# Strassen block products for gate and up, and one pass over the down weights, in the last feed-forward

### Which function is being tuned?

```python
def _L1_ffn_ref(x, gate_t, up_t, down_t, gate_s, up_s, down_s):
    x_flat = x.reshape(Bb * Ss, Hh)                       # 1024 x 512
    gate_w = gate_t.astype(jnp.float32) * gate_s[:, None] # 1792 x 512
    up_w = up_t.astype(jnp.float32) * up_s[:, None]       # 1792 x 512
    down_w = down_t.astype(jnp.float32) * down_s[:, None] # 512 x 1792
    gate_out = x_flat @ gate_w.T
    up_out = x_flat @ up_w.T
    hidden = jax.nn.silu(gate_out) * up_out
    out_flat = hidden @ down_w.T
    return out_flat.reshape(Bb, Ss, -1)
x = x + _L1_ffn_ref(_layernorm(x, axis=-1), ...)
```

### What does the change do?

The first pair of inner tiles is computed as before, for both token halves. For each of the other six pairs, the weight block (2 tiles x 2 halves of the width) times the token block (2 halves of the width x 2 halves of the tokens) is computed with Strassen's scheme in Winograd's form: seven block products in place of eight. GpSimd forms the weight sums s1 to s4, VectorE and GpSimd form the token sums once, VectorE puts the products together from three banks. The down weights are scaled by GpSimd ahead of their split and loaded once. The down product of the first token half collects in banks 4 to 7; that of the second half goes through bank 3 and is added to the residual for each pair. The diff, cut to its core:

```diff
+        token_sum = [xn[:, 0:2, :], xn[:, 2:4, :], parts.rearrange("p (d t) -> p d t", d=2), xn[:, 0:2, :]]
+        held = [[xn[:, 2 * w + n, :] for n in range(2)] for w in range(2)]
...
         @block.gpsimd
-            for tt in range(NT):
-                pool.wait_ge(f1_scaled, tt + 1)
-                pool.tensor_tensor(xres[:, tt, :], scaled[:, tt % 2, :], xres[:, tt, :], ALU.add).then_inc(f1_fin, 1)
+            def scale_dn(n):
...
+            def combine(w, i):
...
+                a11, a12, a21, a22 = [gu_f[:, r, w, CW * d:CW * d + CW] for r in range(2) for d in range(2)]
+                s1, s2, s3, s4 = [parts[:, CW * m:CW * m + CW] for m in range(4)]
+                pool.tensor_tensor(s1, a21, a22, ALU.add).then_inc(f1_parts, 1)
+                pool.tensor_tensor(s3, a11, a21, ALU.subtract).then_inc(f1_parts, 1)
...
+            def hidden_lo(i, m, r, h):
...
+                pool.tensor_tensor(hT[:, 1, i % 2 * 2 + r, cols], sg(r, h), hT[:, 0, i % 2 * 2 + r, cols],
+                                   ALU.subtract).then_inc(f1_hlo, 1)
...
         @block.scalar
+            def factors(w, i):
...
+                act.activation(fa[:, 0, w, 0:2, :].rearrange("p s c -> p (s c)"), gu_f[:, 0, w, :],
+                               ACT.Copy).then_inc(f1_fahi, 1)
+                act.activation(fa[:, 0, w, 2, :], gu_f[:, 1, w, CW:2 * CW], ACT.Copy).then_inc(f1_fahi, 1)
...
+                act.activation(fa[:, 0, w, 3:7, :].rearrange("p s c -> p (s c)"), parts,
+                               ACT.Copy).then_inc(f1_fahi, 1)
...
         @block.vector
+            def pair_(i):
+                for w in range(2):
...
+                    dve.tensor_tensor(c11, bank[1][:], u2, ALU.add).then_inc(f1_sum, 1)
+                    if w:
...
+                        hidden(4 * i, sg(0, 0), c11, sg(0, 0), f0)
...
+                    dve.tensor_tensor(u2, bank[2][:], u2, ALU.add).then_inc(f1_sum, 1)
+                    if w == 0:
+                        factors(1, i)
+                    added(i - 1, 2 * w)
...
+                    dve.tensor_tensor(u3, bank[0][:], u2, ALU.add).then_inc(f1_sum, 1)
...
+                    dve.tensor_tensor(c22, bank[1][:], u3, ALU.add).then_inc(f1_sum, 1)
+                    dve.tensor_tensor(u2, bank[1][:], u2, ALU.add).then_inc(f1_sum, 1)
...
+                    added(i - 1, 2 * w + 1)
...
+                    dve.tensor_tensor(c21, u3, bank[2][:], ALU.subtract).then_inc(f1_sum, 1)
...
+                    dve.tensor_tensor(c12, bank[0][:], u2, ALU.add).then_inc(f1_sum, 1)
...
         @block.tensor
-            for half in range(2):
-                n0 = FT * half
...
-                with pe.Fori(1, FT // 2) as i:
-                    gate_up(2 * i + n0, 0, half)
-                    down(2 * i + (n0 - 1), 1, False, False)
-                    gate_up(2 * i + (n0 + 1), 1, half)
-                    down(2 * i + n0, 0, False, False)
-                down(n0 + FT - 1, 1, False, True)
+            def block_product(w, factor, tokens, dst):
+
+                for d in range(2):
+                    done = product(bank[dst][:], hl(fa, w, factor, slice(d * P, d * P + P)),
+                                   [t[:, d] for t in tokens], d == 0, d == 1)
+                return done.then_inc(f1_p, 1)
...
+            def combined(w, i, ring):
...
+                block_product(w, 0, b11, 0)
+                block_product(w, 1, b21, 1)
...
+                block_product(w, 4, tmx[1], 2)
...
+                down_late(ring, 2 * w, 3)
+                pe.wait_ge(f1_p1, q + 1)
+                block_product(w, 5, tmx[2], 0)
+                pe.wait_ge(f1_sum, 7 * q + 1)
+                block_product(w, 3, tmx[0], 1)
+                pe.wait_ge(f1_added, 4 * i + (2 * w - 3))
+                down_late(ring, 2 * w + 1, 3)
...
+                pe.wait_ge(f1_sum, 7 * q + 2)
+                block_product(w, 2, tmx[3], 2)
+                pe.wait_ge(f1_sum, 7 * q + 3)
+                block_product(w, 6, b22, 0)
+
+            pe.wait_ge(ln_lo_done, 3 * NT + NT // 2)
+            plain(0, 0, 0)
+            folded_step(STEPS1 // UNROLL, 5)
+            ln_T(3, 2)
+            plain(1, 0, 0)
+            ln_T(3, 3)
+            plain(0, 1, 0)
+            plain(1, 1, 0)
+            pe.wait_ge(ln_lo_done, 4 * NT)
+            for r in range(2):
+                for w in range(2):
+                    plain(w, r, 1)
+            pe.wait_ge(a1.added, 2 * STEPS1)
+            for r in range(2):
+                pe.wait_ge(f1_hlo, r + 1)
+                pe.wait_ge(f1_dnsplit, r + 1)
+                down(0, r, r == 0, False)
+            combined(0, 1, 0)
+            combined(1, 1, 0)
+
+            def pair_(i, k):
+
+                ring = (k + 1) % 2 * 2
+                combined(0, i, ring)
+                down(ring, 0, False, False)
+                combined(1, i, ring)
+                down(ring, 1, False, False)
...
+            for q in range(4):
+                down_late(0, q, q)
```

More of the change, by code:

```diff
@@ L608, in _ @@
             folded_loads()
-            sp.dma_start(ds_bc[:], ds.partition_broadcast(P)).then_inc(ds_in, 16)
+            sp.dma_start(ds_bc[:], ds.partition_broadcast(P)).then_inc(const_in, 16)
             sp.wait_ge(a1.T, STEPS1 - 2)
             sp.wait_ge(a1.wo_split[0], KV1)
[L615 to L618, removed]
@@ L620, in load_dn, with load_gu @@
-            def load_dn(f, r, n):
-                wait(sp, f1_dnsplit, n)
-                sp.dma_start(dn_raw[:, r, :], downT[f]).then_inc(f1_dn_in[r], 16)
-            for half in range(2):
-                for r in range(2):
-                    load_gu(r, r, FT * half + r - 1)
-                    load_dn(r, r, FT * half + r - 1)
-                with sp.Fori(1, FT // 2) as i:
+            def load_gu(w, r, i):
+                if isinstance(i, int) and i == 1:
+                    sp.wait_ge(f1_fa, r + 1)
+                elif not isinstance(i, int):
+                    sp.wait_ge(f1_fa, 6 * i + (3 * w - 7))
+                sp.dma_start(gu_raw[:, r, w, :], (gateT, upT)[w][2 * i + r]).then_inc(f1_in[w][r], 16)
@@ new lines, in load_dn @@
+            def load_dn(n):
+                wait(sp, f1_dnsplit, n - 1)
+                sp.dma_start(dn_raw[:, n % 2, :], downT[n]).then_inc(f1_dn_in[n % 2], 16)
+            for r in range(2):
+                for w in range(2):
+                    load_gu(w, r, 0)
+            load_dn(0)
+            load_dn(1)
+            for w in range(2):
+                for r in range(2):
+                    load_gu(w, r, 1)
+            load_dn(2)
+            load_dn(3)
+            with sp.Fori(2, FT // 2) as i:
+                for w in range(2):
@@ new lines, in _ @@
+            combine(0, 1)
+            hidden_lo(0, 2, 0, 1)
+            hidden_lo(0, 3, 1, 1)
+            combine(1, 1)
+            scale_dn(2)
+            scale_dn(3)
+            for i in range(1, FT // 2):
+                if i + 1 < FT // 2:
+                    combine(0, i + 1)
+                if i > 1:
+                    scale_dn(2 * i)
+                    scale_dn(2 * i + 1)
+                if i + 1 < FT // 2:
+                    combine(1, i + 1)
+                hidden_lo(i, 0, 0, 0)
+                hidden_lo(i, 1, 1, 1)
+                hidden_lo(i, 2, 1, 0)
+                hidden_lo(i, 3, 0, 1)
@@ L1008, in hidden @@
[L1008 to L1042, removed]
@@ new lines, in to_float, with dn_float, split_dn @@
+            def to_float(w, i):
+                for r in range(2):
+                    act.wait_ge(f1_in[w][r], 16 * (i + 1))
+                act.activation(gu_f[:, :, w, :], gu_raw[:, :, w, :], ACT.Copy).then_inc(f1_float, 1)
+            def dn_float(n):
+                act.wait_ge(f1_dn_in[n % 2], 16 * (n // 2 + 1))
+                act.activation(dn_f[:, n % 2, :], dn_raw[:, n % 2, :], ACT.Copy).then_inc(f1_dn_float, 1)
+            def split_dn(n):
+                act.wait_ge(f1_dn_scaled, n + 1)
+                wait(act, f1_down, 12 * (n // 2 - 1))
+                act.activation(fdn[:, 0, n % 4, :], dn_f[:, n % 2, :], ACT.Copy).then_inc(f1_dnhi, 1)
@@ new lines, in silu, with hidden, plain_silu @@
+            def silu(n, dst, src, f):
+                act.activation(dst, src, ACT.Silu, scale=gs_sb[:, f:f + 1]).then_inc(f1_silu, 1)
+            def hidden(i, m, r, h):
+                act.wait_ge(f1_hid, 4 * i + m + 1)
+                wait(act, f1_down, 12 * (i - 1))
+                act.activation(hT[:, 0, i % 2 * 2 + r, 512 * h:512 * h + 512], sg(r, h), ACT.Copy).then_inc(f1_hhi, 1)
+            def plain_silu(m):
+                r, h = m % 2, m // 2
+                act.wait_ge(f1_p, 2 * m + 1)
+                silu(m, sg(r, h), bank[2 * r][:], r)
@@ new lines, in token_hi @@
+            def token_hi(m, dve_count, pool_count):
+                wait(act, t_dve, dve_count)
+                wait(act, t_pool, pool_count)
```

(230 more changed lines are left out.)

196 lines of the change are left out of this document (132 added, 64 removed).

### What did one profiled run look like?

The page is one execution under the profiler, slowest core; times in us unless marked ns, Lnnn a source line. Parts: engine busy times, 40 slices in busy tenths (PEclk is TensorE's granted clock), DMA queues, the critical chain, the costliest instruction groups (busy, mean ns, idle before and its releaser), DMA issues.

```text
span 1406.2 us, 25138 instructions
## 1 busy us (share of the span) xinstructions
PE 1351.0 (96%) x7480; PEld 1178.7 (84%) x7480; DVE 863.1 (61%) x1826; ACT 708.6 (50%) x1929; POOL 506.0 (36%) x797
## 2 busy tenths in 40 slices
PE   6978999999999999999999898999999989999998
PEld 6877888888888888888888687999999967888886
DVE  6434666666666666666666766777777785335333
ACT  5555545445455454454545325766766653333332
POOL 2103554455544545545444105555555310001001
PEclk9999999999999999999999999999999998999999
DMA  6683000121012111121000203222222012332331
GB/s 220 237 255 116 31 29 26 52 67 30 22 39 69 34 30 30 45 73 32 25 4 1 76 1 120 80 70 79 79 79 79 19 60 68 101 100 90 98 104 67
DMA packets 79910, 99.68 MB, mean 71 GB/s; under 512 B 15410, under 2 KB 46194, under 8 KB 79732
## 3 DMA queue, kind: packets, MB, share of 16 engines
q1 hardware_dynamic: 79860, 99.05, 22.6%
HBM read 82.18 MB, written 16.84 MB: 70 GB/s over the span
## 4 chain that ended last, share of the span: by engine, by line
PE 90%; DVE 3%; DMA 2%; ACT 2%; SPq 1%; issue 1%; POOL 0%; POOLq 0%; ACTq 0%; DVEq 0%
PE bank L1428 27%; PE bank L1430 26%; PE bank L1429 26%; PE bank L1540 6%; PE bank L1574 1%; PE bank L1575 1%; DMA vscr<-arena 1%; PE bank L1693 1%; PE bank L1467 1%; DVE xn L1098 1%; DVE xnT_lo L1105 1%; PE bank L1686 0%; DMA prob<-wk 0%; DVE arena L1067 0%; SPq L473 0%
## 5 line engine op out<-in xcount | busy, mean ns | idle before, releaser
L1428 PE MATMUL bank<-arena 128*128 128x320 f32 (+2 forms) x952 | 344.1, 361 | 12.0 <-POOL prob L698 5.4
L1430 PE MATMUL bank<-arena 128*128 128x320 f32 (+2 forms) x952 | 338.8, 356 | 0.0
L1429 PE MATMUL bank<-arena 128*128 128x320 f32 (+2 forms) x952 | 337.7, 355 | 0.0
L1166 DVE TENSOR_REDUCE negmax<-bank 128x1 f32<-128x320 f32 x256 | 125.6, 491 | 221.8 <-PE bank L1430 221.8
L879 ACT ACTIVATE arena<-bank 128x384 fp32r<-128x384 f32 x256 | 125.7, 491 | 247.1 <-PE bank L1540 246.8
L1428 PEld LDWEIGHTS bank<-arena 128*128 128x128 f32 x952 | 180.0, 189 | 46.0 <-issue 12.8
L1428 PE MATMUL bank<-xnT_hi,arena 128*128 128x512 f32 x512 | 212.1, 414 | 2.9 <-DVE xnT_lo L1105 2.9
L1429 PEld LDWEIGHTS bank<-arena 128*128 128x128 f32 x952 | 180.3, 189 | 32.2
L1430 PE MATMUL bank<-xnT_lo,arena 128*128 128x512 f32 x512 | 201.9, 394 | 0.0
L1429 PE MATMUL bank<-xnT_hi,arena 128*128 128x512 f32 x512 | 201.7, 394 | 0.0
L1430 PEld LDWEIGHTS bank<-arena 128*128 128x128 f32 x952 | 179.9, 189 | 23.5
(11 more groups left out here) (150 smaller groups left out, 2440.8 us busy)
## 6 DMA issues: line engine op xcount, KB each, us to landing
wo_raw<-wo SPq DMA_DIRECT2D x24, 512.0 KB, 3.6
wq_raw<-wq SPq DMA_DIRECT2D x32, 256.0 KB, 2.7
wq_raw<-wq1T SPq DMA_DIRECT2D x32, 256.0 KB, 2.7
prob<-gateT SPq DMA_DIRECT2D x28, 256.0 KB, 2.8
prob<-upT SPq DMA_DIRECT2D x28, 256.0 KB, 3.5
wo_raw<-downT SPq DMA_DIRECT2D x28, 256.0 KB, 2.6
vscr<-arena SPq DMA_DIRECT2D x24, 256.0 KB, 2.5
arena<-kscr SPq DMA_DIRECT2D x24, 256.0 KB, 3.2
```

Of the source, the lines that this page charges most:

```text
L1166: dve.tensor_reduce(negmax[:, r, 0:1], psS[u % 2][:, 0:keys], AX, ALU.max, negate=True).then_inc(a.negmax, 1)
L1428: pe.matmul(dst, wT[0], mv_[0], start=first, stop=False)
L1429: pe.matmul(dst, wT[1], mv_[0], start=False, stop=False)
L1430: return pe.matmul(dst, wT[0], mv_[1], start=False, stop=last)
```

### How fast was the old version?

| what | value |
|---|---|
| time, median of 3 runs | 1408.11 us (1405.65 to 1408.27) |
| the profiled execution's own time | 1408.36 us |
| its span | 1406.2 us |
| TensorE (PE) busy | 1351.0 us, 96% |
| VectorE (DVE) busy | 863.1 us, 61% |
| ScalarE (ACT) busy | 708.6 us, 50% |
| GpSimd (POOL) busy | 506.0 us, 36% |
| granted TensorE clock, mean | 0.987 |

### What was predicted before the run?

TensorE was taken as the limit in the last feed-forward, before and after. Sum: 1408.1 - 16.3 (matmuls) - 3.7 (end) + 4 (loop waits) + 3 (start) = 1395 us, 8 in 10 between 1387 and 1404.

### What happened to the run time?

New time over old: 0.9961, so close to no change.

The changed kernel takes 1403.48 us, the median of 7 runs (1399.94 to 1404.91), beside 1408.25 us for the kernel before in the same rounds (1405.65 to 1410.58). The ratio is 0.9961, with a 95% interval of 0.9947 to 0.9975: 5.5 us faster by the ratio, between 3.5 and 7.5 us.

A forecast was written before the change was run, and what follows sets the result against it.

The forecast's parts named there:

- the 20 that were to be had by the forecast: Whole kernel: the gain before added costs, 16.3 us from fewer matmuls and 3.7 us at the end.
- The saved matmuls: Six of seven pairs: per weight 48 matmuls become 42, 72 fewer at 0.226 us, 16.3 us, all on the path.
- The end: Behind the last matmul: VectorE's scaling and GpSimd's additions become one VectorE addition from a bank, 3.7 us less.
- The loop over pairs: Combined pairs: TensorE stays the limit; VectorE must empty three banks in time; 0.6 us waiting per pair, 4 us together.
- The start: Before the combined pairs: 6 us waiting plus 1.6 us slow matmuls replace a 3.0 us wait and slow stretch: 3 us more.
- a chain of about 22 us: Start: token sums, GpSimd's halves of them, combined weights and their splits, behind the last transposed tokens, about 22 us.
- the start's waiting: Start: TensorE waits 6 us for the chain of token sums, combined weights and splits.
- the work that covers the chain: Start: some 18 us of matmuls to cover the chain of about 22 us.
- The slow matmuls behind the waits: Start: about eight matmuls at 0.43 us behind the waiting, 1.6 us.
- The strongest way to slower: Twelve half pairs: VectorE 2 us late at banks, eight slow matmuls each, 43 us against 20 gained: 1431 us; slower 0.08.

### Why was the prediction right and where it failed?

The change makes the kernel 5.5 us faster, where 13 us were forecast, and the time of 1403.48 us lies inside the range of 1387 to 1404 us by only 0.5 us. The cause of the gain is the 72 matmuls fewer on a TensorE that the loop keeps busy all of the time: with the eighth block product put back the kernel took 1416.5 us, 13.0 us more by the medians and 14.8 us by the ratios to the kernel before. The cause of the small size is the start of the stage, where GpSimd's and VectorE's operations hold each other up while TensorE waits: with the token sums cut to 8 of 512 tokens the kernel took 1391.4 us, so making them costs 10 to 12 us (by the ratios and by the medians) of the 20 that were to be had by the forecast, and with GpSimd's four of these additions alone cut, 8.8 to 10 us came back.

Point by point:

- **The saved matmuls, forecast 16.3 us on the path: right.** TensorE is busy 100 of 100 us in the loop, with 443 matmuls, before and after. Put back, the matmuls cost 13.0 to 14.8 us in the times and 14.9 us in the profiled spans, where waits shorter by 1.3 us took up most of the rest.
- **The end, forecast 3.7 us: right in its mechanism, 2.9 us.** From the start of the last matmul to the end of the span it is 3.6 us in place of 6.5 us, since one addition from a bank follows it and not a scaling and three additions of GpSimd.
- **The loop over pairs, allowed 4 us as 0.6 us in each pair: near in size, not in place.** TensorE waits 0.9, 1.1, 0.5 and 1.0 us at four places, 3.5 us, and all of them at the first combined pair or the last one. In between VectorE, busy 72% of the time, empties the three banks in time, and no wait stands there.
- **The start, forecast 3 us beyond the loss of the kernel before: this step failed, with 7.7 us.** TensorE waits 8.0 us there (3.28 and 3.37 us, and 1.36 us for a transposed tile, a wait that stays when the token sums are cut) in place of 2.95 us, and behind its waits stand 21 slow matmuls in place of 8, 2.6 us more. The forecast reckoned a chain of about 22 us behind the last transposed tokens and had no term for VectorE and GpSimd holding each other up. VectorE's series alone, from the first token sum to the end of the first factor split, lasts 31.6 us, where its operations' lone durations add up to 17.6 us and its idle time is 1.1 us. The first combined block starts at 1206.03 us, right behind the end of the series at 1205.98 us. Additions and subtractions of 128x1024 with both operands in SBUF take 1.8 to 3.4 us while GpSimd works and 1.22 us while it doesn't; products that read a bank take 0.74 us either way. The two engines go by turns: an addition of VectorE that begins while one of GpSimd runs ends 1.08 us after GpSimd's end, and GpSimd's next one ends 2.25 us after VectorE's. The Trainium skill gives the rule in "SBUF — State Buffer", section "SBUF: two separate sides": whichever of the two starts first has the shared ports for its whole instruction, and the other is blocked meanwhile. These two instructions agree with it.
- **Luck in the start's waiting.** The forecast had 6 us of waiting, and the two long waits come to 6.7 us, although the chain was some 10 us longer than it said. It had the work that covers the chain too small as well: 18 us of matmuls, where 96 stood there, 21.8 us at 0.227 us each, and 4 us more since 21 of them ran at the lower clock.
- **What holding up cost.** With GpSimd's four additions alone cut to 8 of 512 tokens, VectorE's work unchanged, the series fell to 23.9 us with the same 1.1 us of idle time, so the difference is in the durations of its operations and not in waiting for GpSimd's results. The kernel took 1394.1 us beside 1402.9 us, 8.8 us less (10 us by the ratios). In a version with all sums on VectorE, eight useless operations on GpSimd cost 5.3 us (1410.15 beside 1404.87 us; 6.5 us by the ratios), with nothing waiting for their results and with VectorE's idle time unchanged.
- **The slow matmuls behind the waits, forecast 1.6 us: too few.** Behind the two long waits stand 8 and 13 matmuls at 0.43 us in place of 0.23 us, some 4 us. The profiled execution of before had 8 behind its one wait and 14 more at the head of the stage, behind the layer norm's wait. Those 14 are missing from this execution of the changed kernel, but another profiled execution of it has them, so they are no effect of the change.

The profiled spans add up. From the first matmul of the stage to the start of the last it is 241.14 us before (1158.55 to 1399.69) and 235.17 us after (1160.35 to 1395.52), 6.0 us less. Of the 16.3 us, 8.5 us went into waits in this stage (11.5 us after, 3.0 us before), and 1.8 us into steps between matmuls that are too short to be listed as waits: mostly steps of 0.28 to 0.40 us, 17 after and 5 before. The slow matmuls are as many in both executions (21 after, 22 before). With 2.9 us from the end, less 1.8 us by which the stage began later in this execution, that is the 7.1 us between the spans. In the other profiled execution of the changed kernel the stage began as in the kernel before (1158.59 us), with 12.8 us of waits and 29 slow matmuls in it; its span of 1400.2 us is 6.0 us below that of before, near the medians' 5 to 6 us.

Set against the forecast, the start took 4.7 us more, the short steps 1.8 us that it didn't have, the end gave 0.8 us less, and the waits in the loop took 0.5 us less: 6.8 of the 7.6 us between the 13.1 us forecast and the 5.5 us measured. Whether another order of VectorE's operations at the start would lose less was not run.

The strongest way to slower that the forecast named, VectorE late at the banks in every half pair, did not come about: no wait stands in the middle of the loop.

### What carries over to other kernels?

Work moved to GpSimd is not free for VectorE: before two series are laid side by side, count for each operation whether VectorE reads two operands from SBUF, and if so, add the durations of the two engines' operations (here 1.2 us became 1.8 to 3.4 us); operations that read one operand from a PSUM bank overlapped freely here (0.74 us either way). Cutting matmuls paid nearly in full where TensorE never waited (13.0 to 14.9 of 16.3 us); a preparation that must end before the first saved matmul has to be set against it as a whole, with the slow matmuls behind each long wait, and here it ate 10 to 12 us of 20. Moving such a series wholly to VectorE gained nothing (1404.9 us): its work grew by 4.9 us and its idle time by 1.9 us, and GpSimd's other operations still held some of it up.

### What did the runs show of the hardware?

Not foreseen was how long VectorE and GpSimd hold each other up when both have a full queue: each waits for the other's whole instruction, so a VectorE addition or subtraction of 1.22 us took up to 3.40 us and GpSimd's subtraction of 512 columns up to 2.25 us in place of 1.29 us. TensorE's clock fell to its lower level (matmuls 0.43 in place of 0.23 us apart) behind waits of 3.3 and 3.4 us, and behind neither of the waits of 0.9 and 1.1 us in the first combined pair. Behind one and the same wait of 2.9 us it fell in one profiled execution, for 14 matmuls, and not in another.
